# A linear-attention and expert-FFN layer: ScalarE's explicit drains taken out, and sixteen mask multiplies joined into one

**Trace summary.** The page is one execution under the profiler, slowest core; times in us unless marked ns, Lnnn a source line. Parts: engine busy times, 40 slices in busy tenths (PEclk is TensorE's granted clock), DMA queues, the critical chain, the costliest instruction groups (busy, mean ns, idle before and its releaser), DMA issues.

```text
span 5222.1 us, 33510 instructions; the slowest of 8 cores (5206.3 to 5222.1 us)
## 1 busy us (share of the span) xinstructions
PE 1487.4 (28%) x10499; PEld 785.9 (15%) x10499; DVE 1366.5 (26%) x1862; ACT 2181.7 (42%) x2867; POOL 76.7 (1%) x149
## 2 busy tenths in 40 slices
PE   0333333322333322222222222222222002006556
PEld 0111111111111111111111111111111001002222
DVE  0333233231322312222222222112212554432222
ACT  6222222235322266555555555666566003004333
POOL 0000000000000000000000000000000001110000
PEclk9665565555666655555555555555555556557788
DMA  4000000000000000000000000000000675540000
GB/s 129 17 17 17 13 17 16 16 9 9 25 17 17 17 1 4 4 4 4 4 5 4 4 5 4 4 4 4 1 20 0 225 273 172 179 156 17 16 17 16
DMA packets 47338, 193.63 MB, mean 37 GB/s; under 512 B 7226, under 2 KB 8251, under 8 KB 38972
## 3 DMA queue, kind: packets, MB, share of 16 engines
q1 hardware_dynamic: 26428, 115.99, 6.7%
q0 software_dynamic: 20736, 75.51, 4.4%
HBM read 183.08 MB, written 8.39 MB: 37 GB/s over the span
## 4 chain that ended last, share of the span: by engine, by line
ACT 26%; PE 23%; DVE 21%; ACTq 12%; DMA 9%; issue 8%; DVEq 1%; SPq 0%; POOLq 0%; POOL 0%
ACT L53 20%; DVE arena L53 12%; ACTq L52 11%; ACT arena L53 6%; DMA arf<-W 5%; PE ps_a L265 4%; DVE cent L53 3%; DMA wstage<-W 3%; PE ps_b L268 3%; DVE arf L53 3%; PE ps_o L271 2%; DVE stats L53 2%; PE ps_state L389 2%; PE ps_state L802 2%; PE ps_m L781 1%
## 5 line engine op out<-in xcount | busy, mean ns | idle before, releaser
L53 ACT ACT_TABLE_LOAD x1121 | 1438.2, 1283 | 2978.3 <-PE ps_o L271 505.3
L53 DVE TENSOR_TENSOR arena<-arena 128x4096 bf16<-128x4096 bf16 x81 | 358.4, 4425 | 6.4 <-issue 0.4
L53 DVE TENSOR_REDUCE arf<-arf 128x32 f32<-128x512 f32 x64 | 43.9, 686 | 1172.6 <-ACT arena L53 1172.6
L389 PE MATMUL ps_state<-arena 128*128 128x64 bf16 x2048 | 120.3, 240 | 752.9 <-DVEq L53 752.9
L265 PE MATMUL ps_a<-arena 128*128 128x512 bf16 x512 | 223.5, 614 | 178.6 <-ACT arena L53 178.6
L389 PEld LDWEIGHTS ps_state<-arena 128*128 128x128 bf16 x2048 | 113.0, 129 | 775.8 <-issue 775.7
L53 DVE SCALAR_TENSOR_TENSOR arena<-arf,mrep,arena 128x1024 bf16<-128x1024 f32 x112 | 143.8, 1284 | 197.1 <-DMA arf<-W 196.8
L53 ACT CAST arena<-ps_b 128x512 bf16<-128x512 f32 (+1 forms) x399 | 183.2, 459 | 18.6 <-issue 0.7
L53 DVE TENSOR_TENSOR Ksa<-Ksa,ps_m 128x32 f32<-128x32 f32 x64 | 12.0, 188 | 602.9 <-PE ps_m L397 602.9
L53 DVE TENSOR_TENSOR arena<-arena,masku 128x128 bf16<-128x128 bf16 x272 | 61.2, 225 | 402.0 <-ACT arena L53 402.0
L268 PE MATMUL ps_b<-arena 128*128 128x512 bf16 x512 | 163.0, 475 | 0.0
(11 more groups left out here) (142 smaller groups left out, 2554.1 us busy)
## 6 DMA issues: line engine op xcount, KB each, us to landing
arf<-W POOLq DMA_DIRECT2D x128, 512.0 KB, 3.9
wstage<-W SPq DMA_DIRECT2D x64, 1024.0 KB, 5.2
xf<-xr SPq DMA_DIRECT2D x32, 512.0 KB, 3.5
xf<-xp SPq DMA_DIRECT2D x32, 512.0 KB, 3.5
wstage<-wo SPq DMA_DIRECT2D x16, 512.0 KB, 3.6
out<-arf POOLq DMA_DIRECT2D x16, 512.0 KB, 2.9
wstage<-wv SPq DMA_DIRECT2D x8, 512.0 KB, 3.8
wstage<-wqk SPq DMA_DIRECT2D x8, 256.0 KB, 2.7
```

Of the source, the lines that this page charges most:

```text
L53: return fn(*a, **k)
L389: eng.matmul(ps_state[:, col:col + 64], a(A_KF + h * 256 + kc * 128, 128), a(A_VSB + h * 65, 64), start=st, stop=False, skip_group_check=True)
```

**Starting point.**

| | before |
|---|---|
| time, median of 2 runs | 5236.54 us (5236.32 to 5236.75) |
| profiled execution: time, span of the slowest core | 5223.65 us, 5222.1 us |
| ScalarE busy | 2181.7 us (42%), 2867 instructions |
| of that ACT_TABLE_LOAD | 1438.2 us, 1121 of them |
| TensorE matmul busy | 1487.4 us (28%) |
| VectorE busy | 1366.5 us (26%) |
| granted TensorE clock, by core | 0.592 to 0.596 |

**Reference program.**

```python
def step(state, xs):
    qb, kb, vb = xs
    att = jnp.einsum('bhik,bhjk->bhij', qb, kb)
    att = jnp.where(mask, att, 0.0)
    o = jnp.einsum('bhij,bhjv->bhiv', att, vb) + jnp.einsum('bhik,bhkv->bhiv', qb, state)
    state = state + jnp.einsum('bhck,bhcv->bhkv', kb, vb)
    return (state, o)
...
z = jnp.einsum('bthk,bthk->bth', q, jnp.cumsum(k, axis=1))[..., None]
return o / (z + EPS_Z)
...
x = _layernorm(x + attention(x))
h = gelu(x @ w1[sel] + b1[sel])
x = _layernorm(x + 0.3 * ((h @ w2[sel] + b2[sel]) @ Wo + bo))
```

**Patch.** ScalarE's blocks are handed the engine itself in place of the wrapper, so that no drain stands ahead of a ScalarE operation any more. VectorE keeps its wrapper. And the sixteen multiplies of the score tiles by the mask, one in each head's turn, become a single one over all heads, after the last head's square.

```diff
         def SCA(f):
-            return blk.scalar(lambda eng: f(AD(eng)))
+            return blk.scalar(f)
...
                 marks[("attev", h % 2)] = sS.n
-                @VEC
-                def _(eng, h=h):
-                    wge(eng, sS)
-                    inc(eng.tensor_tensor(a(A_ATTM + h * 128, 128), a(A_ATTM + h * 128, 128),
-                                          masku[:], ALU.mult), sV)
+
+            @VEC
+            def _(eng):
+                wge(eng, sS)
+                am = a(A_ATTM, 2048).rearrange("p (h t) -> p h t", t=128)
+                inc(eng.tensor_tensor(am, am, masku[:].unsqueeze(1).broadcast_to([128, 16, 128]),
+                                      ALU.mult), sV)
```

**After the run.** The kernel now needs 2.8% less time.

| | before | after |
|---|---|---|
| time, median | 5231.18 us (5217.69 to 5236.75, 8 runs) | 5080.94 us (5068.49 to 5106.32, 9 runs) |
| ratio | | 0.9722, 95% interval 0.97 to 0.9744 |
| profiled execution, span of core 0 | 5208.3 us | 5063.5 us |
| ScalarE busy, slowest core | 2181.7 us | 2120.2 us |

The change makes the kernel 2.8% faster: about 145 us (0.0278 times 5231), with the interval 134 to 157 us. The prediction was 5136 us. Savings are worked out from the ratio and its interval throughout, as here, and not from the difference of the medians.

The account below looks back on a forecast made before the run. The prediction took the attention chunks as one serial chain in which ScalarE's evictions alternate with other engines. Its terms, 94 + 16 + 10 - 20 = 100 us less, gave 5136 us, range 5075 to 5205.

Parts of the forecast that it names:

- The mechanism: Attention chunks: whatever shortens a ScalarE block mostly shortens the time; without drains, a block's next operation can overlap the one before.
- the largest term: Second and third operations of ScalarE blocks: 0.15 us saved for each of 625, 94 us less.
- The drains at the heads of blocks: Drains ahead of the first operations of 1121 ScalarE blocks: removal saves 16 us in head loops and 10 us elsewhere.
- Later operations of a block: Second and third operations of ScalarE blocks: no gap and some overlap, 0.15 us for each of 625, 94 us less.
- Head loops: Two loops over heads, where ScalarE never waits: table load starts 0.03 us sooner in 544 blocks, 16 us less.
- Blocks that wait: The other 577 ScalarE blocks, which begin idle: 0.03 us each gives 17 us, of which 10 us were kept.
- The joined mask: One mask multiply ahead of the first output matmul: 1.2 us more for each of 17 chunks, 20 us added.
- The table loads stayed: ScalarE blocks: 1121 loads of 1.28 us stay behind their waits; moving ahead of them would save several hundred us.

**Why the prediction was right.**

**The main cause is the end of the enforced gap between two ScalarE operations of one block.** An explicit drain ahead of every operation kept the second of two PSUM copies from starting before the first had ended; without it the second starts 0.11 us before that end in place of 0.06 us after it, 0.17 us sooner. There are 625 such operations (1746 operations in 1121 blocks), 600 of them in the chunks. With the drains taken out of these places alone, the kernel was 94 us faster on the cores of the highest granted clock, which are meant by undisturbed cores below (ratio of the times 0.9847, 0.9803 to 0.9891); with the drains ahead of the first operations of the blocks taken out alone, 55 us (0.9898, 0.9851 to 0.9944); with both, 143 us (0.9754, 0.9709 to 0.9799). The whole change measured 0.9722 (0.97 to 0.9744), about 145 us less in place of the forecast 100. The time, 5081 us, stands 6 us inside the lower edge of the range of 5075 to 5205 us. The mechanism held, and the largest term was right. The drains at the heads of blocks were sized at half of their worth, and the mask was charged where it cost nothing in the sum; both errors point the same way. The chances were less well placed than the mechanism: 0.52 for a change within 2%, 0.46 for what came.

- **Later operations of a block.** The prediction took 0.15 us for each of 625 and 94 us in all, estimated from a gap of 0.06 us and from the fixed part of a short copy. The kernel with this part alone measured 94 us. The trace shows 0.17 us for each, which would be 106 us; why 12 us of it do not show in the time is open. That the sum came out to the microsecond is luck, its size is not. The page "ScalarE: Activation LUTs" of the Trainium skill, section "What ACT_TABLE_LOAD costs", says that back-to-back ACTIVATEs overlap by about 93 ns; the trace after the change shows 0.11 us for two copies (a copy of 0.59 us is followed by the next after 0.48 us).
- **Head loops.** For the 544 blocks of the two loops over heads, where ScalarE never waits, the prediction took half of the 0.06 us between the last operation and the next table load, 16 us. The trace shows 0.05 us, or 27 us.
- **Blocks that wait.** For the other 577 blocks, which begin idle, the prediction kept 10 us. The load began 0.08 us after its releaser in place of 0.12, so 0.04 us for 577 blocks are up to 23 us. The drains ahead of the first operations, of both kinds of block together, measured 55 us when taken out alone (some 8 of them from shorter matmuls), against 26 us in the prediction.
- **The joined mask.** The prediction subtracted 20 us, 1.2 us for each of 17 chunks. The direct price was nearly right: one multiply of 1.23 us in place of 0.23, which puts 1.0 us on the path of a chunk, 17 us. Yet with the mask joined and the drains left in, the ratio was 1.0014 (0.999 to 1.0038), and the whole change was no slower than the drains taken out alone (5066.1 and 5066.6 us on undisturbed cores). The step that failed is that the rest of a chunk would stay as it was: TensorE's matmuls of a core became shorter, by 12 us with the drains in (1475.2 to 1463.0) and by 15 us with them out (1477.9 to 1462.7), because more of them ran at the higher level of the clock.
- **The table loads stayed.** That 1121 loads would remain, each behind its wait, was right, and it decided the size of the result: had they moved ahead of the waits, up to 1.28 us for each block that waits was to be had (an estimate, from the load's time). The evidence was that waits are instructions of their own, on TensorE too, which has no drains. The load is still 1.28 us in each block even where the block before used the same function; in the Trainium skill, "ScalarE activation tables: per-element evaluation and per-set limits", section "Table sets in the compiler and the runtime", it is said that the compiler's back end places the loads per block, and the trace agrees: 1121 blocks, 1121 loads.

The sum with the measured sizes, 94 for the later drains, 55 for the first ones, 17 lost to the mask and 15 given back by TensorE, is 147 us, against 145 us measured.

A reader of the profile before might have gone by the chain of work that ended last, where ScalarE's queue (ACTq), nearly all of it drains, had 12% of the span, 627 us. That is four times what their removal gave. Where drains stand ahead of the later operations alone, their records last 1.59 us in the median, about as long as a table load and the operation behind it: a drain's record runs while the work ahead of it runs, so its time in the chain is mostly time that this work itself takes. The chain before and after the change:

```profile
ACT 26%; PE 23%; DVE 21%; ACTq 12%; DMA 9%; issue 8%; DVEq 1%; SPq 0%; POOLq 0%; POOL 0%
```

```profile
ACT 28%; PE 25%; DVE 22%; issue 15%; DMA 9%; DVEq 1%; ACTq 0%; SPq 0%; POOLq 0%; POOL 0%
```

ScalarE's queue fell from 12% to nothing, but "issue" rose from 8% to 15%, and ACT and PE gained 2 points each.

**What to carry to other kernels.**

A drain ahead of every operation of an engine costs most between two operations that stand next to each other: read its price from the timeline, as the gap between one operation's end and the next one's start plus the overlap that the two have without the drain (0.06 and 0.11 us here), and multiply by the number of followers on the path, not by the number of drains. The share of a queue in the chain, or the drain's own recorded duration, overstates it. And when work is moved from many small steps into one large step on a serial chain, compare also the stages behind it, because TensorE's clock there may change: in this kernel, changes of a microsecond or less in a chunk's steps made the output projection up to 13 us shorter, or left it as it was.

**What the hardware showed that was not expected.**

**The clock in the projection.** With the sixteen masks joined, the output projection of the same chunk (16 matmuls of 512 columns) ran faster. The groups of the projection's matmuls on core 0 (busy us, mean ns of one), in this order: before; mask joined alone; drains out alone; the whole change.

```profile
L494 PE MATMUL ps_a<-arena 128*128 128x512 bf16 x136 | 77.7, 572 | 47.9 <-ACT arena L53 47.9
L494 PE MATMUL ps_b<-arena 128*128 128x512 bf16 x136 | 76.5, 562 | 0.0
```

```profile
L496 PE MATMUL ps_a<-arena 128*128 128x512 bf16 x136 | 73.8, 543 | 47.9 <-ACT arena L53 47.9
L496 PE MATMUL ps_b<-arena 128*128 128x512 bf16 x136 | 72.6, 534 | 0.0
```

```profile
L494 PE MATMUL ps_a<-arena 128*128 128x512 bf16 x136 | 77.3, 568 | 44.1 <-ACT arena L487 44.1
L494 PE MATMUL ps_b<-arena 128*128 128x512 bf16 x136 | 76.3, 561 | 0.0
```

```profile
L496 PE MATMUL ps_a<-arena 128*128 128x512 bf16 x136 | 71.5, 525 | 44.1 <-ACT arena L489 44.1
L496 PE MATMUL ps_b<-arena 128*128 128x512 bf16 x136 | 69.5, 511 | 0.0
```

The sum of both groups falls from 154.2 to 146.4 us with the drains in, and from 153.6 to 141.0 us with them out. The second of the three projections at a chunk's start (512 matmuls of 512 columns) falls too, from 157.8 to 153.8 and from 157.9 to 152.2 us. But it is not the mask as such. The same groups with the masks apart and the drains out ahead of first operations alone:

```profile
L512 PE MATMUL ps_a<-arena 128*128 128x512 bf16 x136 | 71.5, 525 | 47.1 <-ACT arena L71 47.1
L512 PE MATMUL ps_b<-arena 128*128 128x512 bf16 x136 | 69.4, 511 | 0.0
```

Here the sum is 140.9 us, as low as with the whole change, and with the drains out ahead of later operations alone it is 141.5 us. So with the masks apart, taking out either half of the drains shortened the output projection, and taking out both did not. Stretches of 6.6 us from the start of one projection, without and with the joined mask (drains out in both; columns: busy us of TensorE, its weight load, VectorE, ScalarE, GpSimd, then the granted clock, DMA share and GB/s):

```profile
2963.20:2969.80 6.60, 6.24 (x16) 2.15 (x16) 0.15 (x1) 0.00 (x0) 0.00 (x0) 0.59 0.00 0
```

```profile
2961.50:2968.10 6.60, 5.42 (x16) 1.94 (x16) 0.89 (x2) 0.00 (x0) 0.00 (x0) 0.72 0.00 0
```

Each projection begins at the lower level of the clock (1.2 GHz, 0.43 us a matmul) and ends at the higher one (2.4 GHz, 0.21 us); with the joined mask the step came after 8 matmuls in place of 12 in the chunk shown. Ahead of it TensorE did the same work in both, the output loop and eight transposes at a granted clock of 0.50 throughout; what differs is that it had idled 1.0 us longer ahead of the output loop (4.29 us against 3.29). That is not what it takes: with the masks apart and one half of the drains out it had idled 3.38 or 3.29 us there, and the same stretch had a clock of 0.80 or 0.70. The step moves with the timing of the chunk; which part of the timing decides was not tried and stays open.

**A load needs no drain.** Behind each of the 1121 table loads the operation starts 0.01 us after the load, with explicit drains and without them. In the output loop a load starts 0.02 us after the operation ahead of it once the drain is gone. The page "ScalarE: Activation LUTs" of the Trainium skill, section "What ACT_TABLE_LOAD costs", counts about 1380 ns of draining beside the load for every switch to a different set; no row here shows such a time added to a load, and one block with a load and a 128x128 operation takes 1.59 us in all.
